# Expert slots that begin between the second attention's last two tails, with the last attention's masks made in the head and beside the attention

## The edit

The rows of the slots lie in the other half of `q_one`. SyncE waits for the scores of tile 27 instead of tile 31 before it loads, and ahead of the seventh slot's weights for the scores of all tiles. The first slot table is made in iterations 26 to 28 instead of 29 to 31. L2's iterations 32 and 33 (the tails of its last tiles) move into the slot loop, ahead of the first two transposes, and the filling matmuls beside them go; what iterations 34 to 40 did for the routing becomes functions of its own (`route_turned`, `route_logits`, `route`) at other places of the same slots. The masks of L3 are no longer made beside slots 13 to 21: the two triangular ones come from VectorE in the kernel's head, the mask rows are turned before L2's first iteration, and GpSimd makes the three blocks of them beside L2.

```diff
 q_one = sb("q_one", [P, 2, HG, QT * P])
-mask_f = q_one[0:NT, 0, 0:2, :].rearrange("t i f -> t (i f)")
-column_no = probs_space[:, 0:HG * P].rearrange("p (b k) -> p b k", k=P)
+mask_f = context[0:NT, 0:(1 + HG) * P]
+column_no = late[:, 0:HG * P].rearrange("p (b k) -> p b k", k=P)
 slot_hid = probs_space[:, 2 * HID:4 * HID].rearrange("p (b f) -> p b f", b=2)
 slot_xT = xn[:, :, :]
...
-slot_space = q_one[:, 1, :, :].rearrange("p i f -> p (i f)")
+slot_space = q_one[:, 0, :, :].rearrange("p i f -> p (i f)")
 slot_x = slot_space[:, 0:RING * RW].rearrange("p (n d) -> p n d", d=RW)
...
-ROUTE_BEFORE = {-2: NT + 2, 5: NT + 3, 6: NT + 4, 7: NT + 5, 8: NT + 6, 9: NT + 7, 11: NT + 8}
-SECOND_TABLE_FROM, TRANSPOSED_AT, MASKS_FROM = 12, 13, 16
+TAIL_AT = {-2: NT, -1: NT + 1}
+ROUTE_AT = {1: NT + 2, 5: NT + 3, 6: NT + 4, 7: NT + 5, 8: NT + 6, 9: NT + 7, 11: NT + 8}
+FIRST_TABLE_AT = {NT - 6: (0,), NT - 5: (1, 2), NT - 4: (3,)}
+SECOND_TABLE_FROM = 12
 RETURN_FROM = 32
...
-        sp.wait_ge(S("t_s2"), 2 * 2 * NT)
+        sp.wait_ge(S("t_s2"), 2 * (2 * NT - QT))
         sp.wait_ge(S("w_table"), 16 * (NE + 5))
         for s_no in range(NS):
...
             sp.dma_start(slot_x[:, s_no % RING, :], expert_rows[bass.ds(row, P), :]
                          ).then_inc(S(name), 16)
             past(sp, "G_yo", s_no - WEIGHT_RING + 1)
+            if s_no == IN_CONTEXT:
+                sp.wait_ge(S("t_s1"), 2 * 2 * NT)
             name, landed = weights_in(s_no)
             past(sp, name, landed)
...
     const(pool.tensor_copy(ident_bf[:, :], ident[:, :]))
     const(pool.tensor_copy(ident_half[:, :], ident[:, :]))
     settle()
+    pool.iota(slot_no[:, :], [[1, NS]], base=0, channel_multiplier=0,
+              allow_small_or_imprecise_dtypes=True).then_inc(S("fut"), 1)
+    pool.iota(column_no, [[-HR, HG], [1, P]], base=0, channel_multiplier=0,
+              allow_small_or_imprecise_dtypes=True).then_inc(S("fut"), 1)
     const(pool.memset(vals[:, :, :, :], 0.0))
     settle()
...
                 m.then_inc(S("bit_qx"), 1)
+            if j == 6:
+                pool.wait_ge(S("keep_in"), 16)
+                wait(pool, "L1_pv", NT)
+                link(pool.tensor_copy(mask_f[:, 0:P], mask_nat[:, :]))
+            if j == 8:
+                pool.tensor_copy(mask_f[:, P:(1 + HG) * P].rearrange("t (b n j) -> t b n j", b=HG, j=HR),
+                                 mask_f[:, 0:P].rearrange("t (b j) -> t b j", j=HR).unsqueeze(2)
+                                 .broadcast_to([NT, HG, HG, HR])).then_inc(S("mask_f"), 1)
             if j >= 3 and j % 4 == 3 and j < NP - 1:
                 norms(stats_before, 2 * j - 6, 2 * j + 2)
...
     norms(3 * NT, 8, 24)
     norms(3 * NT, 24, NT)
     rounded_F1(4 * NT)
...
+    def keep_masks(i):
+        first, last = KEEP_FROM[i:i + 2]
+        n = last - first
+        if i == 0:
+            pool.wait_ge(S("wT_out"), 2)
+            pool.wait_ge(S("bit_res"), 2 * 2 * NP)
+        pool.tensor_tensor(keep_home[i][:, 0:n], ident_blocks[:, :].unsqueeze(1).unsqueeze(1)
+                           .broadcast_to([P, n, HG, HR]),
+                           keep_all[:, 1:1 + HG, first:last].rearrange("p b t -> p t b").unsqueeze(3)
+                           .broadcast_to([P, n, HG, HR]), ALU.mult).then_inc(S("masks"), 1)
...
         def norm_of_quad(c):
...
         for c in range(NQ):
             norm_of_quad(c)
+            if c < 3:
+                keep_masks(c)
             if 2 <= c:
...
-            elif s_no == 14:
-                pool.wait_ge(S("t_pv"), 2 * 2 * NT)
-                pool.iota(column_no, [[-HR, HG], [1, P]], base=0, channel_multiplier=0,
-                          allow_small_or_imprecise_dtypes=True).then_inc(S("fut"), 1)
             elif s_no == 15:
                 up_begins()
...
         routing_weights(0)
-        load_table(ACT.Gelu_apprx_tanh)
-        act.wait_ge(S("t_pv"), 2 * 2 * NT)
         for t in range(-2, NS):
-            if t in ROUTE_BEFORE:
-                iteration(ROUTE_BEFORE[t])
+            if t in TAIL_AT:
+                iteration(TAIL_AT[t])
+            if t == -2:
+                load_table(ACT.Gelu_apprx_tanh)
+                act.wait_ge(S("t_pv"), 2 * 2 * NT)
             for i in LAST_HEAD.get(t, ()):
                 last_iteration(i)
             if live(t + 2, NS):
...
                 past(act, "G_hp", t + 1)
                 act.activation(slot_xT[:, t % 2, :], bank[2 + t % 2][:, 0:P], ACT.Copy
                                ).then_inc(S("G_xe"), 1)
...
                 pe.wait_ge(S("bit_hm"), 2 * NP)
             if layer == "L2" and t == 0:
                 pe.wait_ge(S("stats"), NT * 5)
+                pe.wait_ge(S("wT_out"), 2)
+            if layer == "L2" and t == -2:
+                pe.wait_ge(S("mask_f"), 1)
+                pe.wait_ge(S("bit_he"), 2 * NP)
+                for i in range(1 + HG):
+                    m = pe.transpose(bank[4][:, i * NT:(i + 1) * NT], mask_f[:, i * P:(i + 1) * P],
+                                     ident[0:NT, 0:NT])
+                m.then_inc(S("wT"), 1)
             if masked and t == -2:
-                pe.wait_ge(S("masks"), 1)
+                pe.wait_ge(S("masks"), 3)
...
         iteration = attention("L2")
         bit_ffn("F1", True, range(-4, NP), iteration)
     if "L2" in phases:
-        for t in range(-2, NT + 2):
+        for t in range(-2, NT):
             iteration(t)
-            if t >= NT:
-                pe.wait_ge(S("t_mx"), 2 * 2 * NT)
-                fill_wait(4, 0)
...
-        def last_weights():
-            pe.wait_ge(S("mask_f"), 1)
-            pe.wait_ge(S("R_cnt"), NQ)
-            for i in range(1 + HG):
-                m = pe.transpose(bank[7][:, i * NT:(i + 1) * NT], mask_f[:, i * P:(i + 1) * P],
-                                 ident[0:NT, 0:NT])
-            m.then_inc(S("wT"), 1)
+        def route_turned(t):
+            w = t - R_XT
+            past(pe, "R_lg", min(w, NT))
+            past(pe, "R_cnt", (t - R_RANK + QT - 1) // QT)
+            if live(w):
+                pe.wait_ge(S("R_xn"), w + 1)
+                pe.transpose(bank[7][:, 2 * P:3 * P], ring[:, w % ROUTE_RING, 0:P], ident[:, :]
+                             ).then_inc(S("R_xt"), 1)
+
+        def route_logits(t):
+            w = t - R_XT
+            if live(w):
+                pe.wait_ge(S("R_xe"), w + 1)
+                pe.matmul(bank[7][:, P:P + NE], xnT[:, w % 2, :], switch_w[:, :], start=True, stop=True
+                          ).then_inc(S("R_lp"), 1)
+            c = quad_done(t, R_RANK)
+            if c is not None:
+                pe.wait_ge(S("R_hot"), c + 1)
+                for n, counted in enumerate((earlier, ones_bf)):
+                    m = pe.matmul(bank[7][:, P + (n + 1) * QT * NE:P + (n + 2) * QT * NE], counted[:, :],
+                                  hot[:, c % 2, :, :].rearrange("k t e -> k (t e)"), start=True, stop=True)
+                m.then_inc(S("R_rank"), 1)
...
         for t in range(-2, NS + 1):
-            if t in ROUTE_BEFORE:
-                iteration(ROUTE_BEFORE[t])
+            if t in TAIL_AT:
+                iteration(TAIL_AT[t])
             for i in LAST_HEAD.get(t, ()):
-                if i == -6:
-                    pe.wait_ge(S("wT_out"), 2)
                 last_iteration(i)
-            if t == -2:
-                fill_wait(6, 0)
-            if t == TRANSPOSED_AT:
-                last_weights()
...
+            if t in ROUTE_AT:
+                route_turned(ROUTE_AT[t])
             if live(t + 1, NS):
                 pe.wait_ge(S("G_xe"), t + 2)
...
                            AX.X, ALU.add))
     link(dve.tensor_reduce(max_row[:, :], head_of[:, :].rearrange("p (i g) -> p i g", i=HG), AX.X, ALU.add))
     dve.sem_inc(S("one_head"), 1)
+    row_no, product = small[:, 0, 0:1], xnT_quad[:, 0:HR]
+    dve.wait_ge(S("fut"), 2)
+    link(dve.tensor_reduce(ident_blocks[:, :], ident[:, :].rearrange("p (b j) -> p j b", j=HR),
+                           AX.X, ALU.add))
+    link(dve.tensor_copy(ident_blocks_bf[:, :], ident_blocks[:, :]))
+    link(dve.tensor_tensor(product, ident_blocks[:, :], slot_no[:, 0:HR], ALU.mult))
+    link(dve.tensor_reduce(row_no, product, AX.X, ALU.add))
+    link(dve.tensor_scalar(future_rep[:, :, :], column_no, row_no, NEG, ALU.is_gt, ALU.mult))
+    link(dve.tensor_scalar(past_rep[:, :, :], column_no, row_no, NEG, ALU.is_lt, ALU.mult))
     def chunk_stats(c):
...
             c = quad_done(t, R_HOT)
             if layer == "L2" and c is not None:
                 hot_experts(c)
-            if layer == "L2" and t == NT + 2:
-                mask_rows()
+            if layer == "L2" and t == -1:
+                dve.wait_ge(S("wT"), 3)
+                link(dve.tensor_scalar(keep_all[:, :, :].rearrange("p n t -> p (n t)"),
+                                       bank[4][:, 0:(1 + HG) * NT], 0.0, None, ALU.is_equal))
+                dve.sem_inc(S("wT_out"), 1)
```

(54 more changed lines are left out.)

## The computation

```python
def _L2_xattn_ref(q, kv, mem, w_q, w_kv, w_concat):        # 16 heads of 8
    kvp = jnp.concatenate([mem, kv], axis=1) @ w_kv
    k, v = (kvp[..., :D_HEAD], kvp[..., D_HEAD:])
    attn_prob = softmax(einsum('bhid,bjd->bhij', qh, k) / sqrt(D_HEAD))
    return einsum('bhij,bjd->bhid', attn_prob, v) @ w_concat

def _L2_ffn_ref(x, switch_w, switch_b, w1, b1, w2, b2):    # E, F = 8, 512
    t = x.reshape(-1, d)
    route_prob = softmax(t @ switch_w + switch_b)
    routes = argmax(route_prob)
    for e in range(8):
        y = gelu(t @ w1[e] + b1[e]) @ w2[e] + b2[e]
        out = where(routes == e, y, out)
    return out * max(route_prob)

def _L3_xattn_ref(x, encoder_output, mask, WQ, WK, WV, WO):
    scores = einsum('bhqd,bhkd->bhqk', q, k) / sqrt(8)
    m = mask[:, None, :, None] + triu(ones, 1)
    return einsum(softmax(where(m != 0, -1e9, scores)), v) @ WO

x = x + tanh(g_xattn[2]) * _L2_xattn_ref(_layernorm(x), ctx_1024, ctx_1024, ...)
x = x + tanh(g_ffn[2]) * _L2_ffn_ref(_layernorm(x), ...)
x = x + tanh(g_xattn[3]) * _L3_xattn_ref(_layernorm(x), ctx_1024, mask_BxS2_ik0, ...)
```

## Baseline

| | before |
|---|---|
| time, median of 3 | 1068.98 us (1066.32 to 1071.27) |
| the profiled execution's own time | 1060.93 us |
| its span in the profile | 1059.2 us |
| TensorE matmul busy | 901.8 us (85%) |
| VectorE busy | 741.0 us (70%) |
| ScalarE busy | 684.2 us (65%) |
| GpSimd busy | 468.1 us (44%) |
| chain of waits: TensorE, VectorE | 59%, 22% |

### Profiler output for the unedited kernel

One profiled execution on the slowest core, in us unless ns is written; L12 is line 12 of the kernel. 1 busy time (PEld: TensorE's weight loads), 2 busy tenths in 40 slices (PEclk: granted clock), 3 DMA queues, 4 the chain that ended last, 5 costly groups with the idle time before them and its releaser, 6 DMA issues.

```text
span 1059.2 us, 29185 instructions
## 1 busy us (share of the span) xinstructions
PE 901.8 (85%) x9567; PEld 559.0 (53%) x9567; DVE 741.0 (70%) x2005; ACT 684.2 (65%) x1499; POOL 468.1 (44%) x1000
## 2 busy tenths in 40 slices
PE   3898888995768756689999998897899899999998
PEld 3644444442446523334555544697864445554698
DVE  3567777665998979967888887447537776667444
ACT  3656666554876656677777764564666677775565
POOL 5422367661215523420134443678751259885300
PEclk9999999896668957899999999999999999999999
DMA  6988677636799994000000000777820001110011
GB/s 192 156 98 95 53 98 88 81 47 137 185 131 180 179 179 66 1 1 2 3 7 12 12 14 14 199 214 195 267 65 22 2 3 41 42 43 2 12 35 35
DMA packets 300443, 84.95 MB, mean 80 GB/s; under 512 B 211929, under 2 KB 287097, under 8 KB 300314
## 3 DMA queue, kind: packets, MB, share of 16 engines
q1 hardware_dynamic: 293962, 67.11, 37.6%
q0 software_dynamic: 5488, 15.88, 4.6%
q10 hardware_dynamic: 864, 0.27, 0.1%
HBM read 50.70 MB, written 35.51 MB: 81 GB/s over the span
## 4 chain that ended last, share of the span: by engine, by line
PE 59%; DVE 22%; issue 8%; POOL 3%; ACT 3%; DMA 2%; SPq 1%; DVEq 0%; ACTq 0%; POOLq 0%
PE bank L1312 16%; DVE nmax L1783 8%; PE bank L1344 6%; PE bank L1434 3%; PE bank L1636 3%; PE bank L1326 3%; PE bank L1666 3%; PE bank L1674 3%; PE bank L1624 3%; DVE small L1965 2%; PE bank L1315 2%; PE bank L1443 2%; PE bank L1302 2%; DVE stats L1713 2%; DVE q_one L1997 1%
## 5 line engine op out<-in xcount | busy, mean ns | idle before, releaser
L1783 DVE TENSOR_REDUCE nmax<-bank 128x8 f32<-128x1024 f32 x192 | 234.7, 1222 | 124.2 <-PE bank L1315 122.7
L986 ACT ACTIVATE probs_space<-bank 128x1024 f32<-128x1024 f32 x192 | 196.5, 1023 | 149.0 <-PE bank L1326 148.1
L1312 PE MATMUL bank<-q_one,k_all 32*128 32x512 f32 x768 | 216.8, 633 | 30.4 <-DVE nmax L1783 26.7
L1315 PE MATMUL bank<-k_one,q_all 32*128 32x512 f32 x768 | 216.1, 636 | 2.2 <-DVE nmax L1783 0.9
L1344 PEld LDWEIGHTS bank<-probs_space,vals 128*32 128x32 f32 x3072 | 72.8, 110 | 122.3 <-issue 121.9
L1344 PE MATMUL bank<-probs_space,vals 128*32 128x128 f32 x3072 | 125.0, 281 | 0.0
L1312 PEld LDWEIGHTS bank<-q_one,k_all 32*128 32x128 f32 x768 | 61.9, 184 | 59.5 <-issue 55.5
L747 POOL CAST nmax_parts<-nmax 128x16 bf16<-128x16 f32 x64 | 12.6, 196 | 159.6 <-DVE nmax L1783 143.9
L996 ACT ACTIVATE k_one<-k_all,one_head 128x512 f32<-128x512 f32 x96 | 68.9, 722 | 20.8 <-DVE k_all L1807 19.3
L648 POOL TENSOR_TENSOR var_b<-stats 128x8 f32<-128x8 f32 (+3 forms) x32 | 6.8, 213 | 169.6 <-DVE stats L1713 168.2
L1326 PE MATMUL bank<-nmax_one,ones_bf 12*128 12x512 bf16 x384 | 78.4, 380 | 0.0
(11 more groups left out here) (300 smaller groups left out, 2213.5 us busy)
## 6 DMA issues: line engine op xcount, KB each, us to landing
expert_rows<-zeros SPq DMA_DIRECT2D x8, 2322.0 KB, 34.3
context<-expert_w SPq DMA_DIRECT2D x31, 322.0 KB
k_one<-expert_w SPq DMA_DIRECT2D x15, 322.0 KB
late<-_L_ffn_down_weights_dram POOLq DMA_DIRECT2D x9, 512.0 KB, 5.2
late<-in_L_ffn_up_weights_dram POOLq DMA_DIRECT2D x9, 512.0 KB, 3.9
q_one<-expert_rows SPq DMA_DIRECT2D x46, 64.5 KB
q_scratch<-late SPq DMA_DIRECT2D x8, 256.0 KB
v_scratch<-moe_w SPq DMA_DIRECT2D x8, 256.0 KB
```

The source lines that it names most:

```text
L986: act.activation(probs[:, 2 * g:2 * g + 2, :, :].rearrange("k g i q -> k (g i q)"), bank_pair[1][:, :, :].rearrange("k g f -> k (g f)"), A ...
L1312: pe.matmul(bank[2 + s], group(k_all, u, 2 * g + s), group(q_one, u, 2 * g + s), start=not masked, stop=False)
L1315: m = pe.matmul(bank[s], group(q_all, v, 2 * f + s), group(k_one, v, 2 * f + s), start=not masked, stop=True)
L1783: dve.tensor_reduce(nmax[:, u % 2, 0, :].rearrange("q (g i) -> q g i", i=HG)[:, 2 * g:2 * g + 2, :], bank_pair[0][:, :, :].rearrange("q g ...
```

## Measured

The kernel now needs 0.92% more time.

The changed kernel takes 1075.80 us (median of 9 runs, 1072.66 to 1081.25) against 1066.32 us for the kernel before in the same comparison (9 runs, 1059.30 to 1071.27). The ratio is 1.0092, with a 95% interval of 1.0061 to 1.0123: slower by about 9.8 us, where 6 us faster was forecast. The profiled execution took 1081.25 us, its span is 1079.5 us.

What follows compares the result with a forecast made beforehand. TensorE was taken as nearly full between the second attention's last tiles and the last attention's start, except in three places. Terms -7 - 4 + 4 + 1 = -6 us on 1069.0 gave 1063.0 us, 8 times in 10 within 1055.0 to 1070.0.

Steps and rivals of the forecast that it cites:

- The passage to the slots: From the second attention's last tiles to the first expert slot: earlier row loads put slot 0's matmul near 668, gaining 7 us.
- The masks out of the slots: Inside the expert slots: moving masks away frees 5.5 us, GpSimd's stores take back about 1.5 us, a gain of 4 us.
- The hole: In the slots, 720 to 740 us: TensorE does 122 matmuls against 168 in the stretch before, a loss of 5.5 us.
- The first table among the maxima: Slot table moved into three iterations paced by VectorE's maxima: some twenty small operations make about 4.7 us, charged 4 us.
- The head: Masks made in the kernel's head: with GpSimd's copies beside the attention, they may cost 1 us.
- The route by which the forecast named a slower time: Table delays maxima, lowering TensorE's clock in tiles 27 to 30; GpSimd's stores hold the slots: 1072 us; slower overall 0.10.
- the sum's last term: Masks in the head and GpSimd's copies beside the attention together: may cost 1 us.
- its first term: The passage from the second attention to the expert slots: a gain of 7 us.

## Review

### Why the prediction was wrong

The main cause of the slowdown is a term that the prediction all but left out. It charged 1 us, from no row, for the masks in the head and GpSimd's copies beside the attention together. GpSimd's three mask products, of 2.85, 2.85 and 1.97 us, each held a 16-element copy of VectorE that takes 0.12 us otherwise (2.73, 2.73 and 1.85 us in the trace), in the middle of the chain that leads to the maxima. With only the products left out, the kernel took 1066.93 us instead of 1075.80, a ratio to the kernel before of 1.0031 instead of 1.0092. With only such products added to the kernel before it became slower by 0.38% (0.05% to 0.72%). Cut into slices of one tile, the same products left a ratio of 1.0029. The Trainium skill, SBUF — State Buffer, section Who interferes with whom, says that a copy or cast of VectorE in a two-port mode and a GpSimd instruction exclude each other, and that whichever starts first keeps the port pair for its whole length. This trace agrees: the copy, issued 0.15 us after the product, ends 0.03 us after it, and behind a slice it takes 0.29 us. Which mode the copy is in, the trace does not say. GpSimd's 44% of busy time says nothing on this.

Point by point:

- *The passage to the slots, a gain of 7 us for loads that start some 10 us earlier.* Wrong. The forecast took 675.1 us, where the chain of waits next names a slot's matmul, for the start of the first slot. TensorE's timeline before has the first slot's `w1` at 671.55 us; the one at 675 us is the third slot's. TensorE waited for rows only 0.48 and 0.33 us there, at the third and the fourth slot, so that early loads had little to win:

```profile
671.55 1.16 PE L1624 MATMUL bank<-xn,context 128*128 128x128 f32 x8 [0.23 <-ACT xn L1175]
673.19 0.33 PE L1616 MATMUL bank<-ident,q_one 128*128 128x128 f32 x1 [0.48 <-DMA q_one<-expert_rows]
...
674.75 0.33 PE L1616 MATMUL bank<-ident,q_one 128*128 128x128 f32 x1 [0.33 <-DMA q_one<-expert_rows]
674.97 1.13 PE L1624 MATMUL bank<-xn,context 128*128 128x128 f32 x8
```

SyncE issued the first row load at 665.98 us; at 664.9 it began to read the table. In the changed kernel it does so 16.4 us earlier, counted from tile 29's residual, and yet the stretch from tile 29's residual to slot 0's result, which was 14.1 us, became 12.3 in the changed kernel and 9.9 with the products left out: the gain is 1.7 us, at most 4.2. In the changed kernel these slots also ran at half clock (a granted clock of 0.57 in 686 to 694 us, that is mostly the level of 1.2 GHz instead of 2.4).

- *The masks out of the slots, a gain of 4 us.* The hole went: slots 16 to 19 are 1.9 us apart instead of up to 5.3. The stretch from slot 16 to 33 fell by 1.6 us only. Of the 5.5 us that the hole cost by its sum the forecast expected GpSimd's stores to take back 1.5; 3.9 were taken back, and TensorE's new waits there are for the slots' rows, 1.29, 0.32 and 0.99 us at slots 23 to 25 in the changed kernel. The second half's rows are loaded only when the last scatter has landed, and this wait had lain hidden behind the masks. With the products left out and the scatters issued first it was gone, and the stretch took 39.1 us instead of 40.8; TensorE then waited 2.13 and 1.90 us for the rows of slots 33 and 36, and its clock fell behind these waits. The wait at slot 36 is in every run, 1.39 us in the kernel before and 2.19 us in the changed one. Just ahead of slots 33 and 36 SyncE waits for GpSimd's stores and loads the returned rows; the chain of waits of the changed kernel shows this order at slot 36 (a store's landing, the load of returned rows, the slot's rows, TensorE's transpose). Its 16 DMA engines are busy 99% in 760 to 776 us, so that a full queue may hold these rows as well. Taking those loads away was not tried.

```profile
757.19 5.32 DMA token_rows<-early,slot_row_int
...
762.57 0.39 SPq L547
...
763.81 6.39 DMA q_one<-expert_rows
770.25 0.33 PE bank L1663
```

- *The first table among the maxima, a cost of 4 us.* Right in kind, somewhat small: tiles 24 to 29 took 35.0 us instead of 29.2, a cost of 5.8 us, in three profiles of four that had it early (33.8 us in the fourth, with the products in slices), and with the table alone put back it was 29.2 again. Five table operations stand in VectorE's queue right between the choice of experts and a maximum that TensorE then waits 3.00 us for, 1.96 us before:

```profile
650.10 0.19 DVE L1995 TENSOR_TENSOR hot<-expert_no,late 128x32 bf16<-128x32 f32 x1
650.21 0.16 DVE L2129 TENSOR_SCALAR fill<-ends 128x8 f32<-128x8 f32 x1
...
651.03 0.17 DVE L2135 COPY fill<-fill 128x8 f32<-128x8 f32 x1
651.23 1.23 DVE L1843 TENSOR_REDUCE nmax<-bank 128x8 f32<-128x1024 f32 x1
```

Behind that the granted clock is 0.68 for 16 us. It is 0.89 at the same place in the kernel before and with the table put back, so that part of the 5.8 us is clock and not only the operations' own time. Putting the table back did not make the kernel faster: TensorE then waited 2.54 us for the table ahead of L2's last tails, and the passage took 15.1 us.

- *The head.* Costs nothing that can be seen: the two triangular masks take 0.49 us each there, while rows of `x` are still on their way, and L0's first residual starts 0.25 us later; between two executions with the old head it differs by 0.50 us.
- *Not foreseen:* the routing inside the slots rather than ahead of them makes slots 0 to 16 slower by 2.1 us in all, in every run that had it (37.0 us against 34.9); no run took it alone.

The route by which the forecast named a slower time, the table lowering the clock and the stores holding the slots, is there in part, but comes to a few us; the products are not in it. The step that failed first is the sum's last term: 1 us for work that costs 6.5 us by the ratios and 8.9 us in the profile, of which 3 us are the lower clock after the second product. The second is its first term, 7 us of gain at the passage where 1.7 us came: even with the products left out the kernel was not faster, at a ratio of 1.0031 (0.9998 to 1.0064).

### What to carry to other kernels

Moving work to an engine with time to spare is priced by what its instructions hold, not by that engine's busy share: look for the shortest VectorE copy or cast on the critical chain and ask what it costs if a whole GpSimd instruction stands ahead of it. Where such work has to lie there, cut it into instructions no longer than the slack, even though the sum grows. And read the start of a stage from the timeline, not from the next name in the chain of waits; when a visible stall is taken away, ask which wait had ended just inside it. And when work moves into a loop, look at what the engine waits for ahead of that loop: here L2's last tails came to stand behind the wait for the slot table, so the table had to be early.

### What the runs showed of the hardware

- A GpSimd product of 2.85 us held a VectorE copy of 128x16 for 2.73 us; beside twelve products of 0.37 us each (4.42 us in all) the copy took 0.29 us, and they stretched a 128x512 multiplication from 0.48 to 1.52 us.
- The same mask operation of VectorE took 2.43 us in the kernel before, beside a GpSimd product of 1.78 us, and 0.49 us in the head, where it now stands.
- TensorE's granted clock was 0.61 in 548 to 556 us, 0.68 in 652 to 668 and 0.57 in 686 to 694, so in good part the lower level of 1.2 GHz. Just before, TensorE had waited 1.10 and 1.15 us in the first place, 3.00 us in the second, and 0.46, 0.46 and 0.79 us between the tails' short matmuls in the third. The same waits of the first place did not lower it when the products were added to the kernel before (granted clock 1.00 in 543 to 551 us), nor those of the third when the products were left out: the three held copies cost 5.7 us in one execution and 8.9 in another.
- Without the products, waits of 0.80, 0.51, 0.56 and 1.96 us for slots' rows left the granted clock at 1.00 (747 to 763 us); with the scatters issued first as well, waits of 2.13 and 1.90 us stand with 0.79 (742 to 758 us).
